# Routing of a fused embedding, attention and expert layer: its small vector operations put at other places

**Profiler page.** How to read it: one execution, slowest core, us unless ns; L and a number is a source line. 1 busy time by engine, 2 the same in 40 slices (tenths; PEclk the granted TensorE clock), 3 DMA queues, 4 the chain that set the end, 5 groups by cost and what they waited for, 6 DMA issues and landing times.

```text
span 685.8 us, 18039 instructions
## 1 busy us (share of the span) xinstructions
PE 615.0 (90%) x6992; PEld 507.2 (74%) x6993; DVE 367.6 (54%) x781; ACT 280.2 (41%) x710; POOL 267.2 (39%) x326
## 2 busy tenths in 40 slices
PE   8889999999998898989789899999999999999600
PEld 6556677676776675558789799999999999999600
DVE  5466787887878888534767323223223232232155
ACT  2656748668445253432223232332423323324123
POOL 6100203101030014442164677645545555455347
PEclk9999999999999998559999999999999999999955
DMA  7765674856310713049421212221222222222143
GB/s 244 259 221 190 215 232 167 284 173 247 108 49 2 278 58 162 33 153 409 134 39 24 39 33 38 38 38 31 38 39 32 41 34 38 38 31 38 20 151 128
DMA packets 38028, 77.64 MB, mean 113 GB/s; under 512 B 6512, under 2 KB 26160, under 8 KB 35792
## 3 DMA queue, kind: packets, MB, share of 16 engines
q1 hardware_dynamic: 28240, 65.23, 27.3%
q0 software_dynamic: 9728, 11.56, 10.3%
HBM read 62.98 MB, written 13.79 MB: 112 GB/s over the span
## 4 chain that ended last, share of the span: by engine, by line
PE 66%; DVE 9%; ACT 7%; issue 5%; DMA 4%; POOL 3%; DVEq 2%; POOLq 2%; SPq 1%; ACTq 0%
PE bank L851 19%; PE quad L837 19%; ACT region L1142 3%; DVE work L1311 2%; PE bank L1801 2%; PE bank L1679 2%; DMA region<-table 2%; PE bank L1779 2%; PE quad L1752 2%; PE quad L1719 2%; ACT region L1110 2%; PE bank L1933 2%; PE quad L1689 1%; PE bank L1792 1%; PE quad L1918 1%
## 5 line engine op out<-in xcount | busy, mean ns | idle before, releaser
L837 PEld LDWEIGHTS quad<-work,scratch 128*128 128x128 f32 x1376 | 160.2, 192 | 4.1 <-issue 1.3
L851 PE MATMUL bank<-region,work 128*128 x688 | 159.2, 386 | 3.2 <-ACT work L504 2.3
L837 PE MATMUL quad<-work,scratch 128*128 128x128 f32 x1376 | 160.7, 275 | 1.4 <-issue 0.9
L851 PEld LDWEIGHTS bank<-region,work 128*128 128x128 f32 x688 | 129.7, 193 | 20.7 <-issue 4.1
L443 POOL DMA_INDIRECT sum_rows<-work x43 | 82.7, 1923 | 119.3 <-DVE work L731 115.9
L728 DVE TENSOR_TENSOR work<-bank,work 128x256 f32<-128x256 f32 x43 | 18.3, 425 | 165.4 <-PE bank L851 163.5
L496 ACT ACTIVATE work<-bank 128x256 f32<-128x256 f32 x43 | 16.5, 383 | 217.4 <-PE bank L826 217.4
L504 ACT ACTIVATE work<-quad,scratch 128x128 f32<-128x128 f32 x344 | 93.1, 391 | 4.6 <-PE quad L837 4.6
L1311 DVE TENSOR_REDUCE work<-quad 128x4 f32<-128x1024 f32 (+1 forms) x48 | 56.5, 1220 | 19.3 <-PE quad L1715 14.7
L1142 ACT ACTIVATE region<-quad 128x1024 f32<-128x1024 f32 x48 | 46.7, 1029 | 31.9 <-PE quad L1752 30.1
L1110 ACT ACTIVATE region<-region 128x1000 f32<-128x1000 f32 x52 | 53.7, 1039 | 14.2 <-DMA region<-table 14.0
(11 more groups left out here) (279 smaller groups left out, 881.5 us busy)
## 6 DMA issues: line engine op xcount, KB each, us to landing
region<-table SPq DMA_DIRECT2D x64, 500.0 KB, 4.5
region<-w SPq DMA_DIRECT2D x16, 1024.0 KB, 12.4
region<-sum_rows SPq DMA_DIRECT2D x9, 256.0 KB, 4.8
work<-x_patches SPq DMA_DIRECT2D x8, 256.0 KB, 5.4
n_rows<-region SPq DMA_DIRECT2D x8, 256.0 KB, 3.2
sum_rows<-region SPq DMA_DIRECT2D x8, 256.0 KB, 3.6
out<-region SPq DMA_DIRECT2D x8, 256.0 KB, 2.2
early_rows<-region SPq DMA_DIRECT2D x4, 256.0 KB, 6.3
```

What stands on the lines that cost most here:

```text
L837: last = nc.tensor.matmul(hid[par][c // 4][:, c % 4 * P:c % 4 * P + P], w1_cur[:, par, k, c * P:c * P + P], xg_t[:, k, :], start=(k == 0), ...
L851: last = nc.tensor.matmul(y_ps[par][:, 0:D], h_t[:, par, c, :], w2_sb[:, e, c, :], start=(c == 0), stop=(c == FC - 1))
```

**Timings so far.**

| what | value |
|---|---|
| time, median of 3 runs (lowest to highest) | 685.3 us (682.9 to 687.7) |
| the profiled execution: own time, span | 688.09 us, 685.8 us |
| TensorE matmul (PE) busy | 615.0 us (90%) |
| TensorE weight load (PEld) busy | 507.2 us (74%) |
| VectorE (DVE) busy | 367.6 us (54%) |
| ScalarE (ACT) busy | 280.2 us (41%) |
| GpSimd (POOL) busy | 267.2 us (39%) |
| mean granted clock of TensorE | 0.937 |
| chain of waits by engine | PE 66%, DVE 9%, ACT 7%, issue 5%, DMA 4%, POOL 3% |

**Reference program.**

```python
h = einsum('bnf,fd->bnd', patches(x), W)                      # 256 tokens of 256
h = layernorm(h) * gamma
t = clip(round(table * scale), -1, 1) / scale                 # scale = 1 / mean(|table|)
h = concatenate([h, t[x_txt]], axis=1)                        # 288 tokens an image
n = layernorm(h)
c = n @ W_DKV
k, v, q = c @ W_UK, c @ W_UV, n @ W_UQ                         # 16 heads of 16
h = h + softmax(causal(q k^T / 4)) v @ W_O
n = layernorm(h)
logits = n @ Wr.T + br
top_v, top_i = top_k(logits, 2)
w = softmax(top_v)                                            # two weights for each token
o = sum over the two experts e of  w_e * (relu(n @ W1[e].T + b1[e]) @ W2[e].T + b2[e])
out = h + layernorm(n + o) * gamma2 + beta2
```

**Patch.** Early routing: the first pick (early_first) goes from the end of round 6 to its start, the second pick from round 7 to round 6, the two prefix products on TensorE ahead of the turned scores of round 7. The ranks are cut in two, and their first half (early_blocks_of_experts) stands in round 7 where the second pick was; the softmax weights of the early pairs (early_weights) go from text step 2 into round 7. The list of experts goes from text step 3 to the start of the text steps; the slot one-hots and the index list go to the ends of steps 1, 2, 4 and 6, and one slot piece ahead of the first step.

Late routing: the copy of block 2's weights goes ahead of the late pick, the ranks are cut in two (late_places is the second half), and the pieces stand one or two blocks later than before; TensorE's products for them move with them. GpSimd issues gather(3) ahead of its wait for the rows of sums. Functions that only moved are cut to their heads here.

```diff
--- before.py
+++ after.py
@@ -449,12 +449,13 @@
             pool.wait_ge(s_lg, B + 1)
             weights_for(0)
             weights_for(1)
+            gather(3)
             pool.wait_ge(s_acc, 16 * (B + 1))
             for n in range(NBLK):
                 if n + 3 == EB:
                     pool.wait_ge(s_idx, 6)
                     pool.wait_ge(s_n2st, 16 * (B + 1))
-                if n + 3 < NBLK:
+                if n and n + 3 < NBLK:
                     gather(n + 3)
                 scatter(n)
                 if n + 2 == EB:
@@ -645,6 +646,8 @@
                 dve.drain()
                 nc.vector.tensor_scalar(jump, jump, float(P), None, ALU.mult)
                 nc.vector.tensor_scalar(lim, fends, float(P), None, ALU.mult)
+
+            def late_places():
                 nc.vector.scalar_tensor_tensor(tot.rearrange(ET_, e=E), fbase[:, :, None].broadcast_to([P, E, TILES]),
                                                float(P), tot.rearrange(ET_, e=E), ALU.mult, ALU.add)
                 dve.drain()
@@ -735,32 +738,35 @@
             dve.wait_ge(s_lw1, 16 * (E + 1))
             weights_of(0, 0, True)
             weights_of(1, 1, True)
+            weights_of(2, 0, False)
             dve.wait_ge(s_lg, B + 1)
             for i in range(IT):
                 last = nc.vector.tensor_tensor(logit[:, B * IT + i, :], b_misc[:, i * E:i * E + E], br_bc[:], ALU.add)
             last.then_inc(s_lge, 1)
 
             late_pick()
-            weights_of(2, 0, False)
-            late_ranks()
-            late_weights()
             dve.wait_ge(s_b2, 16)
             rows_out(0, 0, True)
             weights_of(3, 1, False)
-            late_hot(0)
+            late_weights()
+            late_ranks()
             rows_out(1, 1, True)
             weights_of(4, 0, False)
-            late_hot(1)
+            late_places()
             rows_out(2, 0, False)
             weights_of(5, 1, False)
+            late_hot(0)
+            late_hot(1)
+            rows_out(3, 1, False)
+            weights_of(6, 0, False)
             late_hot(2)
             late_hot(3)
-            rows_out(3, 1, False)
-            weights_of(6, 0, False)
+            rows_out(4, 0, False)
+            weights_of(7, 1, False)
             late_experts()
             late_index()
-            rows_out(4, 0, False)
-            for n in range(5, EB):
+            rows_out(5, 1, False)
+            for n in range(6, EB):
                 weights_of(n + 2, n % 2, False)
                 rows_out(n, n % 2, False)
             dve.wait_ge(s_blk, 2)
@@ -868,20 +874,24 @@
             rows_t(1, 1)
             up(1, 1, True)
             rows_t(2, 0)
-            late_prefix()
             pe.wait_ge(s_lw2, 16 * E)
             down(0, 0, True)
             for n in range(1, EB):
                 up(n + 1, 1 - n % 2, False)
-                if n in (2, 3):
-                    late_rows(n - 2)
+                if n == 1:
+                    late_prefix()
                 if n == 4:
-                    late_rows(2)
+                    late_rows(1)
+                if n == 5:
                     late_rows(3)
                 rows_t(n + 2, n % 2)
                 if n + 2 == EB:
                     pe.wait_ge(s_blk, 2)
                 down(n, n % 2, n == 1)
+                if n == 3:
+                    late_rows(0)
+                if n == 4:
+                    late_rows(2)
             with pe.Fori(EB // 2, (NBLK - 3) // 2) as i:
                 for par in range(2):
                     n = i * 2 + par
@@ -1184,8 +1194,9 @@
                     nc.scalar.activation(k_all[:, :, :, NI:T], b_proj[:].rearrange("p (f b n) -> p f b n", f=2, b=B),
                                          ACT.Copy).then_inc(s_ke, 1)
                 exps(b, 2)
-            act.wait_ge(s_dl, 1)
-            nc.scalar.activation(margin_e[:, ET:2 * ET], margin_e[:, 0:ET], ACT.Exp).then_inc(s_de, 1)
+                if b + 2 == B:
+                    act.wait_ge(s_dl, 1)
+                    nc.scalar.activation(margin_e[:, ET:2 * ET], margin_e[:, 0:ET], ACT.Exp).then_inc(s_de, 1)
 
             def text_exp(b, half):
                 s = b % 2
@@ -1412,6 +1423,49 @@
...
+            def early_blocks_of_experts():
+                dve.wait_ge(s_dp, 1)
+                nc.vector.tensor_copy(tot_sb_e.rearrange("p (e t) -> p t e", e=E), tot_e.rearrange(TE, t=ET))
...
+                nc.vector.tensor_scalar(lim_e, fends_e, float(P), None, ALU.mult)
+                nc.vector.scalar_tensor_tensor(tot_sb_e.rearrange(ET_, e=E), fbase_e[:, :, None].broadcast_to([P, E, ET]),
+                                               float(P), tot_sb_e.rearrange(ET_, e=E), ALU.mult, ALU.add)
+
+            def early_ranks():
+                dve.drain()
+                nc.vector.tensor_tensor(cut_e.rearrange(TE, t=ET), pref_e.rearrange(TE, t=ET),
...
+                slots(dve, (o1_e, o2_e), cut_e, tot_sb_e, incl_e, small_e, ET)
+
+            def early_experts():
+                nc.vector.tensor_tensor(cut_e.rearrange("p (b e) -> p b e", e=E),
...
+                nc.vector.tensor_scalar(expert_of[:, 0:EB], tot_sb_e[:, 0:EB], float(E - 1), None, ALU.min).then_inc(s_blk, 1)
+
+            def early_weights():
+                dve.wait_ge(s_de, 1)
...
@@ -1438,12 +1492,16 @@
             for b in range(B):
                 if b:
                     context(b - 1, 0, 0)
+                if b + 2 == B:
+                    early_first()
                 maxima(b, 0)
                 if b:
                     context(b - 1, 0, 1)
                 if b >= 2:
                     router_logits(b - 2)
                 scan(b, ON_DVE[0])
+                if b + 1 == B:
+                    early_weights()
                 maxima(b, 1)
                 if b:
                     context(b - 1, 1, 0)
@@ -1457,9 +1515,9 @@
                 if b + 2 < B:
                     embed_stats(b + 2)
                 elif b + 2 == B:
-                    early_first()
+                    early_second()
                 else:
-                    early_second()
+                    early_blocks_of_experts()
                 if b:
                     after_attention(b - 1)
                 values_out(b + 1, b_proj[:])
@@ -1473,47 +1531,6 @@
...
-            def early_ranks():
-                dve.wait_ge(s_dp, 1)
...
@@ -1564,11 +1581,13 @@
                 last.then_inc(s_tcx, 1)
 
             early_ranks()
+            early_experts()
             context(B - 1, 0, 0)
             text_maxima(0, 0)
             context(B - 1, 0, 1)
             text_maxima(0, 1)
             text_sums(0, 0)
+            early_slots(0)
             context(B - 1, 1, 0)
             for b in range(1, B + 2):
                 if b < B:
@@ -1577,17 +1596,7 @@
                     text_sums(b - 1, 1)
                     if b == 1:
                         context(B - 1, 1, 1)
-                    if b <= 4:
-                        early_slots(b - 1)
-                    if b == 2:
-                        early_weights()
-                    if b == 3:
-                        early_experts()
-                    if b == 4:
-                        early_blocks()
                     text_turned_out(b - 1, 0)
-                if b == 6:
-                    early_index()
                 if b == 2:
                     attention_sum(B - 1)
                 if b == 3:
@@ -1608,6 +1617,13 @@
                     after_norm(B - 1, n2)
                 if b % TG == 1 and b > 1:
                     text_context(b // TG - 1)
+
+                if b in (1, 2, 4):
+                    early_slots((b + 2) // 2)
+                if b == 4:
+                    early_blocks()
+                if b == 6:
+                    early_index()
             after_attention(B)
             router_logits(B - 1)
             after_norm(B, n1)
@@ -1867,6 +1883,12 @@
                     pe.wait_ge(s_ce, B)
                     pe.wait_ge(s_hr, B)
                     nc.tensor.matmul(b_misc[:, 0:1], ones[:], psum_abs[:], start=True, stop=True).then_inc(s_scl, 1)
+                if b == B - 1:
+
+                    pe.wait_ge(s_oh, 1)
+                    pe.wait_ge(s_ce, B + 1)
+                    nc.tensor.matmul(pref_e, tri, etmp[2], start=True, stop=True)
+                    nc.tensor.matmul(tot_e, ones[:], etmp[2], start=True, stop=True).then_inc(s_dp, 1)
                 turned_scores(b, 0)
                 if b:
                     project_out(b - 1)
@@ -1876,11 +1898,6 @@
                 else:
                     text_values()
                 turned_scores(b, 1)
-                if b == B - 1:
-
-                    pe.wait_ge(s_oh, 1)
-                    nc.tensor.matmul(pref_e, tri, etmp[2], start=True, stop=True)
-                    nc.tensor.matmul(tot_e, ones[:], etmp[2], start=True, stop=True).then_inc(s_dp, 1)
                 pe.wait_ge(s_ve, b + 2)
                 keys(b + 1, b_proj)
```

(64 more changed lines are left out.)

**After the run.** New time over old: 0.9898, so faster.

The changed kernel takes 679.2 us (median of 20 runs) beside 685.5 us (20 runs): a ratio of 0.9898, 95% interval 0.9876 to 0.9920, some 6 to 7 us. All medians here count every execution, while the ratios leave out those over 1.5% above the fastest of their kernel: one of the 20 here, and one each of four and of six with the early part alone. The spans of the two profiled executions, 685.8 and 678.9 us, differ by 6.9 us.

The account below looks back on a forecast made before the run. TensorE was taken to bound most of the kernel, held up at two places by VectorE's routing. The terms -2.4 + 1.0 - 1.5 = -2.9 us gave 682 us, leaned to 681 us for the clock, range 667 to 687 us.

Parts of the forecast that it names:

- The waits at the start of the text steps: From 260 to 270 us TensorE waits 2.74 us; moving VectorE's early routing ahead was to save 2.4 us net.
- The clock: Text steps, granted 0.50 from 280 to 290 us: shorter waits might keep it up, 10 to 15 us more; possible, not likely.
- 1 us charged for the first pick ahead of the maxima of round 6: Round 6: early_first now stands ahead of the first maxima on VectorE, charged as 1 us lost.
- 1.5 us for an earlier gather of block 8 in the tail: Tail: block 4's scatter no longer stands behind the index list, so the gather goes out about 1.5 us earlier.
- The strongest way to the other side: Tail: late pick, 5 us later behind block 2's weights, drags index list and block 8's gather; 689 us, no own chance.

**Why the time is what it is, and where the prediction was right and wrong.**

The main cause: TensorE's clock. In the kernel before, three waits of 0.66, 0.99 and 1.08 us at text steps 2 and 3, where VectorE ran late with its routing, were followed by a fall of the granted clock to half (1.2 GHz), which lasted nearly to the end of the text steps, some 37 us. The change moves the first half of the early ranks and the early weights ahead of the text steps; the waits shrink to 0.29, nothing and 0.74 us, and the clock stays at full (2.4 GHz) until some 32 us into the text steps instead of 18. The text steps take 48.35 instead of 57.86 us: 1.9 us of the difference come from the waits themselves and 7.1 us from the stretch that runs at half before and at full after. Two runs show that the clock is no bystander. With these two pieces put back among the text steps, and all else as changed, the kernel took 1.004 of the time before instead of 0.990 (690.4 us beside 687.0), and its clock fell at the same steps again; the two pieces were not put back one by one, so what each gives is not shown. With the kernel before left as it was and 11 us of useless products of zeros given to TensorE in the text steps, the clock stayed up to 291 us, the text steps were 2.4 us shorter and the kernel was 0.8% faster (682.1 beside 687.0 us), part of which lies in the tail and is not shown to come from these products. With the early part alone the kernel took 0.990 and, on another chip, 0.988 of the time before (680.2 beside 687.0 us, 676.1 beside 684.2), with the late part alone 1.001 (688.0 beside 687.0; the estimated ratio is 1.004).

Point by point. I predicted 681 us, from -2.4 us for the waits, +1.0 for the first pick, -1.5 for the tail and a lean of 1 us to the clock; the median is 679.2. That the two lie so near is largely luck, since the gain came from other terms than I had put there.

- The waits at the start of the text steps, put at 2.4 us: right in kind and a little too large. They gave 1.9 us.
- The clock, named as what could make the gain larger, "possible, not likely", at 10 to 15 us, with 1 us leaned to it in the sum: this was the step that failed. It was weighed wrongly, since I held that steps at the full clock would wait on VectorE and lose the clock again. They did wait, but in pieces of up to about 0.7 us until 282 us, and the clock fell only after a wait of 1.07 us at 283 us. It gave 7.1 us of the 9.5 in the text steps, net of these new waits. That is less than the 10 to 15 us. The later steps lose the clock in the changed kernel too, but even in an execution of it in which the clock stayed full through all the text scores, the text steps were only 1.4 us shorter (46.99 us).
- 1 us charged for the first pick ahead of the maxima of round 6: wrong, no cost shows. From round 6 to the first text scores it is 52.55 us before (from 197.81 us) and 52.46 us after (from 200.72 us). The maxima ended at 204.78 us, and the next scores, at 205.55 us, stood behind the router's product, which ended at 205.36 us.
- 1.5 us for an earlier gather of block 8 in the tail: wrong. I took the scatter of block 4 for what held it. In the changed kernel the scatter is out of its way, but the index list itself ends at 373.03 us, 71.5 us behind the product with W_O, where before it had ended at 373.68 us, 65.5 us behind it. So the gather goes out at the same place (71.65 and 71.78 us). TensorE gets to its wait for it 2.8 us sooner (70.0 instead of 72.8 us behind the product with W_O), most of it because a down product that took 5.40 us at half clock takes 3.62, and waits longer there, 4.49 instead of 2.13 us.
- The strongest way to the other side, the late pick dragging the index list with it to 689 us: half true. The list did come 6 us later against the product with W_O, but the 6.2 us between the list and the gather before (373.68 to 379.87 us), in which GpSimd waited for block 4's output and scattered it, shrank to 0.3, and the tail stayed as long as it was. With the late part alone the kernel was 0.4% slower by the estimated ratio, whose interval begins at 1.0003; why, no trace settles, as its profiled run was among its fastest.

The Trainium skill, page "TensorE: Matmul & The Clock Gate", section "HAM oscillation — how this bites in real kernels", tells of waits for DMA, longer than the products between them, after which the next products run at half clock, and advises ordering the work so that the engine stays warm. This case agrees in kind only: text scores of 0.71 us behind short waits and 1.21 us behind the longer ones. The page has long waits and a short loss at each; here three waits of about 1 us cost the clock for some 37 us.

**What to carry to other kernels.**

Where a stretch runs at half clock, look for the waits just ahead of the fall, not at the stretch: TensorE reads as 100% busy there, and no longer waits for the engine that caused it. The waits may be worth several times their length: here 1.9 us less of waiting came with text steps 9.5 us shorter. To learn what the clock is worth without moving anything, give TensorE useless products in those waits, and count their own length (11 us here) against what they give. And where two conditions hold an instruction, such as a scatter and an index list, taking one away only pays up to the other: work out when that one ends in the new order.

**What the runs showed of the hardware that was not expected.**

Once at half, the clock did not come back for some 37 us of the text steps, although the profile counts TensorE as busy for 10.00 of 10 us from 270 to 280 us, and again from 290 to 300 us. In the tail it came back within one product: 5.40 us for the down product behind the gather, 3.62 us for the next one. What sets the two apart, these runs don't tell.

A wait of one length does not always cost the clock. Behind waits of 2.13 and 2.04 us for the gather of block 8 the down product took 5.40 us, in the kernel before and in one execution with the early part alone; in another with the early part alone, behind 2.11 us, and with the products of zeros, behind 2.04 us, it took 3.72 us.

The clock also differs between executions of one program. The 20 executions of the changed kernel had half-clock times (worked out as 2 x (1 - mean granted clock) x span) from 46 to 83 us: the fastest (674.6 us) had the least, and the slowest (685.1 us) had as much as the median of the kernel before and gained next to nothing. With the early part alone, too, one execution of four and one of six had 82 and 83 us, and took 684.7 and 685.1 us. No trace of these three was kept, so where they lost the clock is not shown. In two profiled executions of the changed kernel the clock fell in text step 6 in one and stayed full through all sixteen text scores in the other (text steps of 48.35 and 46.99 us). A gain that hangs on the clock needs more runs to be seen than one that doesn't.
